# Transposes by DMA, a down product one tile later, and two passes moved to ScalarE in the last feed-forward phase

### What does this kernel compute?

```python
def _L1_ffn_ref(x, gate_w, gate_b, val_w, val_b, out_w, out_b):   # D_MODEL 512, HIDDEN 2048
    def bit_linear(x, w, b):
        gamma_x = jnp.clip(jnp.max(jnp.abs(x), axis=-1, keepdims=True), 1e-05, None)
        scale_x = 127.0 / gamma_x
        x_dq = jnp.clip(jnp.round(x * scale_x), -128.0, 127.0) / scale_x
        gamma_w = jnp.clip(jnp.mean(jnp.abs(w)), 1e-05, None)
        w_dq = jnp.clip(jnp.round(w / gamma_w), -1.0, 1.0) * gamma_w
        return jnp.einsum('bsd,hd->bsh', x_dq, w_dq) + b
    gate = jax.nn.silu(bit_linear(x, gate_w, gate_b))
    val = bit_linear(x, val_w, val_b)
    return bit_linear(gate * val, out_w, out_b)
...
x = x + _L1_ffn_ref(_layernorm(x, axis=-1), ...)
```

### What was edited?

It acts in phase d only (`crossbar=True`, and with biases `skew=True`). The rounded input and the rounded hidden activation are transposed by DMA from the sync queue, SBUF to SBUF, instead of by TensorE and ScalarE; the first input tile and the last hidden tile keep the old way. The down product of tile n runs in tile n+2, between the two halves, into the upper half of another PSUM area. ScalarE normalises the input from the third tile on, with a bias that GpSimd makes, and ScalarE rounds the second half of the hidden activation to bf16. The core of the diff, regrouped by engine:

```diff
+    skew = crossbar and biased
-    xqT = t.sb("xqT", [P, KC, P], BF16)
+    xq_f = xn if crossbar else t.sb("xq_f", [P, D])
+    xqTs = [t.sb(f"xqT{i}", [P, KC, P], BF16) for i in range(1 + crossbar)]
-    y_ps = y_T if biased else area[1][:, 0:D]
+    y_ps = area[3][:, D:2 * D] if skew else y_T if biased else area[1][:, 0:D]
+    LO = H2 // P
...
+        def turn_x(n):                                   # sync
+            sp.wait_ge(ln["xq"], n + 1)
+            if n > 1:
+                sp.wait_ge(full["up"], 2 * (n - 1))
+            sp.dma_start_transpose(xqT_of(n)[:, :, :], xq[:, :]).then_inc(turned["x"], 16)
+        def turn_hq(n):
+            if n > 0:
+                sp.wait_ge(full["y"], n)
+            sp.wait_ge(hs["hq"], n + 1)
+            sp.dma_start_transpose(hqT[:, 0:LO, :], hq[:, 0:LO * P]).then_inc(turned["lo"], 16)
+            sp.wait_ge(hs["hq1"], n + 1)
+            sp.dma_start_transpose(hqT[:, LO:HC, :], hq[:, LO * P:width]).then_inc(turned["hi"], 16)
+        def crossbar_tile(n, k):
...
+            row = n - 2 if skew else n - 1
+            if 0 <= row < NT:
+                sp.wait_ge(done["y"], row + 1)
+                sp.dma_start(out_t[row], y[:, :]).then_inc(stored, 16)
...
+            if n + 3 < NT:
+                load_x(n + 3)
+            if front and not (skew and n == NT - 1):
+                turn_hq(n)
+            if prep:
+                turn_x(n + 2)
...
+        def crossbar_front(n, k):                        # tensor
...
+                for half_no in range(2):
+                    for w, a, name in ((w_gate, 0, "gate"), (w_up, 1, "up")):
...
+                        if skew and n > 1 and (half_no, a) == (1, 1):
+                            pe.wait_ge(done["y"], n - 1)
...
+                        products(half_no, w, a, xqT_of(n)).then_inc(full[name], 1)
+                    if skew and half_no == 0 and n > 1:
+                        pe.wait_ge(done["up"], 2 * n)
+                        last_product(n - 2)
...
+        def crossbar_tile(n, k, between):                # scalar
...
+                for half_no in range(2):
...
+                        act.activation(hid(gate, half_no), hid(gate, half_no), ACT.Silu).then_inc(hs["silu"], 1)
...
+            if skew and prep:
+                act.wait_ge(ln["nb"], n + 3)
+                act.wait_ge(ln["xq"], n + 2)
+                act.activation(xn[:, :], x_ln[:, :], ACT.Identity, bias=nbias[:, :], scale=rstd[:, :]).then_inc(ln["xn"], 1)
+            if front:
+                act.wait_ge(hs["inv"], n + 1)
+                for half_no in range(2):
+                    act.activation(hid(h, half_no), hid(h, half_no), ACT.Identity, bias=magic, scale=h_inv[:, :]).then_inc(hs["hq_f"], 1)
+                if not (skew and n == NT - 1):
+                    act.wait_ge(hs["hq_f"], 2 * n + 2)
+                    if n > 0:
+                        act.wait_ge(turned["hi"], 16 * n)
+                    act.activation(hid(hq, 1), hid(h, 1), ACT.Identity, bias=minus_magic).then_inc(hs["hq1"], 1)
+            if prep:
+                quantise_x(n + 2, 2)
...
             pool.tensor_tensor(r[:, :], v[:, :], half, ALU.pow).then_inc(chain["rstd"], 1)   # gpsimd
+            if skew:
+                pool.wait_ge(chain["rstd"], n)
+                pool.tensor_scalar(nbias[:, :], mom[:, 0:1], r[:, :], -1.0, ALU.mult, ALU.mult).then_inc(chain["nb"], 1)
...
-                for half_no in range(2):
+                for half_no in range(1 if crossbar else 2):
                     pool.wait_ge(hs["hq_f"], 2 * n + half_no + 1)
-                    if half_no == 0 and k > 0:
+                    if crossbar and k > 0:
+                        pool.wait_ge(turned["lo"], 16 * n)
+                        pool.wait_ge(turned["hi"], 16 * n)
+                    elif half_no == 0 and k > 0:
                         pool.wait_ge(full["hqT"], n)
...
+        def skewed_tile(n):                              # vector
+            front, _, _, next_x, prep = parts(n)
+            if front:
+                gate_up_biased(n, 0, n)
+            if n > 1:
+                y_row(n - 2)
+            if n > 0:
+                dequant_h(n - 1, n > 1)
+            if not front:
+                y_row(n - 1)
+                return
+            gate_up_biased(n, 1, n)
+            h_max_of(n, 0)
+            if prep:
+                x_moments(n + 2)
+            h_max_of(n, 1)
+            h_chain(n)
+            if next_x:
+                dequant_x(n + 1)
+            if prep:
+                x_scale(n + 2, 2)
...
```

More of the change, by code:

```diff
@@ L715, in ffn_phase @@
         HELD.pop("softmax_attention")(t, lambda area, ident, up_free: ffn_program(
-            nc, d, t, width, biased, ternary, src, dst, w_scale, area, ident, up_free))
+            nc, d, t, width, biased, ternary, src, dst, w_scale, area, ident, up_free, crossbar=True))
         return
@@ L722, in ffn_phase, with ffn_program @@
     HELD["ffn"] = t, ffn, lambda sp: store_last(sp, last_rows), last_rows
-def ffn_program(nc, d, t, width, biased, ternary, src, dst, w_scale, area, ident=None, up_free=None):
+def ffn_program(nc, d, t, width, biased, ternary, src, dst, w_scale, area, ident=None, up_free=None, crossbar=False):
+    skew = crossbar and biased
     HC = width // P
@@ L749, in ffn_program @@
     half, eps, magic, minus_magic, carrier = (consts[:, i:i + 1] for i in range(5))
-    x_ln, xn, xq_f = (t.sb(n, [P, D]) for n in ("x_ln", "xn", "xq_f"))
+    x_ln, xn = (t.sb(n, [P, D]) for n in ("x_ln", "xn"))
+    xq_f = xn if crossbar else t.sb("xq_f", [P, D])
     xq = t.sb("xq", [P, D], BF16)
-    xqT = t.sb("xqT", [P, KC, P], BF16)
+    xqTs = [t.sb(f"xqT{i}", [P, KC, P], BF16) for i in range(1 + crossbar)]
+    nbias = t.sb("nbias", [P, 1]) if skew else None
     stats_moments = t.sb("stats", [P, 8])
@@ L764, in ffn_program @@
         y, ynT = t.sb("y", [P, D]), t.sb("ynT", [P, KC, P])
-    full = t.sems("full", "xqT ynT gate up hqT_lo hqT y")
-    done = t.sems("done", "xqT ynT gate up hqT_lo hqT_hi y")
+    full = t.sems("full", "xqT gate up hqT_lo hqT y" + (" ynT" if not biased else ""))
+    done = t.sems("done", "xqT gate up hqT_lo hqT_hi y" + (" ynT" if not biased else ""))
+    turned = t.sems("turned", "x lo hi") if crossbar else None
     loaded = t.sems("loaded", "const bias x res gate up down")
     init_done, ident_ready = t.sem("init_done"), t.sem("ident_ready")
-    ln = t.sems("ln", "stats mom var rstd xn max step inv dq xq_f xq")
+    ln = t.sems("ln", "stats mom var rstd xn max step inv dq xq_f xq" + (" nb" if skew else ""))
     lny = t.sems("lny", "stats mom var rstd yn") if not biased else None
-    hs = t.sems("h", "prod max top step inv dq hq_f hq silu")
-    res_ready = t.sem("res_ready")
-    stored, storedT = t.sem("stored"), t.sem("storedT")
+    hs = t.sems("h", "max top step inv dq hq_f hq" + (" prod silu" if biased else "") + (" hq1" if crossbar else ""))
+    res_ready = t.sem("res_ready") if biased else None
+    stored, storedT = t.sem("stored"), t.sem("storedT") if not biased else None
     x_t = src.rearrange("(t p) n -> t p n", p=P)
@@ L782, in ffn_program, with xqT_of @@
     y_T = area[2][:, D:2 * D]
-    y_ps = y_T if biased else area[1][:, 0:D]
+    y_ps = area[3][:, D:2 * D] if skew else y_T if biased else area[1][:, 0:D]
+    LO = H2 // P
+    def xqT_of(n):
+        return xqTs[n % 2 if crossbar else 0]
     def x_area(n):
@@ L793, in run @@
             for n in range(NT + 1):
+                tile(n, n)
+            return
+        if crossbar:
+            for n in range(B_LOOP_END):
                 tile(n, n)
@@ L832, in load_rest, with load_x @@
             load_weights(2, "down", w_down)
+        def load_x(n):
+            sp.wait_ge(ln["xn"], n)
+            sp.dma_start(x_ln[:, :], x_t[n]).then_inc(loaded["x"], 16)
+        def turn_x(n):
[11 more added lines that the diff above has]
+        def crossbar_tile(n, k):
+            front, mid, late, _, prep = parts(k)
+            if n == 0:
+                load_x(2)
+            if late:
+                sp.wait_ge(done["ynT"], n - 1)
+                sp.dma_start(d["xnT"][n - 2], ynT[:, :, :]).then_inc(storedT, 16)
+            row = n - 2 if skew else n - 1
+            if 0 <= row < NT:
+                sp.wait_ge(done["y"], row + 1)
+                sp.dma_start(out_t[row], y[:, :]).then_inc(stored, 16)
+            if n == 0 or row >= 0:
+                if row + 1 < NT:
+                    sp.dma_start(x_res[:, :], x_t[max(row + 1, 0)]).then_inc(loaded["res"], 16)
+            if skew and n == NT:
+                sp.wait_ge(done["y"], NT)
+                sp.dma_start(out_t[NT - 1], y[:, :]).then_inc(stored, 16)
+            if n == 0:
+                turn_x(1)
+            if n + 3 < NT:
[4 more added lines that the diff above has]
+                turn_x(n + 2)
         def tile(n, k):
             front, mid, late, _, prep = parts(k)
+            if crossbar:
```

(237 more changed lines are left out.)

### Where does the old version spend its time?

The page is one execution under the profiler, slowest core; times in us unless marked ns, Lnnn a source line. Parts: engine busy times, 40 slices in busy tenths (PEclk is TensorE's granted clock), DMA queues, the critical chain, the costliest instruction groups (busy, mean ns, idle before and its releaser), DMA issues.

```text
span 1751.5 us, 29464 instructions
## 1 busy us (share of the span) xinstructions
PE 1670.3 (95%) x9988; PEld 1352.9 (77%) x9988; DVE 1283.5 (73%) x2805; ACT 1043.4 (60%) x2094; POOL 835.9 (48%) x870
## 2 busy tenths in 40 slices
PE   7999999899888999999999999999999999889997
PEld 6999999655456888988889888888888888744443
DVE  4333666488677687797878878778787777789996
ACT  4654555366566566675656656656576565556665
POOL 1111111255466546365453644635546354358886
PEclk9999999899998999999999999999999999899999
DMA  8754666522443211214212123131223311232121
GB/s 291 280 233 188 239 248 259 212 90 96 141 135 137 85 61 53 92 49 152 66 61 84 49 86 133 49 97 48 74 71 121 97 48 64 87 132 73 55 73 43
DMA packets 94082, 203.67 MB, mean 116 GB/s; under 512 B 8336, under 2 KB 42128, under 8 KB 89616
## 3 DMA queue, kind: packets, MB, share of 16 engines
q1 hardware_dynamic: 93968, 202.22, 33.0%
HBM read 157.23 MB, written 44.96 MB: 115 GB/s over the span
## 4 chain that ended last, share of the span: by engine, by line
PE 52%; DVE 7%; POOL 6%; issue 3%; ACT 1%; DVEq 0%; POOLq 0%
PE c_A L65 17%; PE c_D L65 8%; PE c_C L65 5%; PE c_B L65 5%; PE c_B L1468 3%; POOL d_h L1067 2%; PE c_C L1468 2%; PE c_C L1459 2%; PE c_D L1459 2%; PE d_ps L882 2%; PE c_A L1459 2%; PE c_B L1459 1%; DVE d_up L1136 1%; POOL d_x_res L1074 1%; DVE d_gate L1133 1%
## 5 line engine op out<-in xcount | busy, mean ns | idle before, releaser
L1635 ACT ACTIVATE c_probs<-c_probs,c_n_bias,c_q_scale 128x384 f32<-128x384 f32 (+1 forms) x256 | 192.5, 754 | 173.8 <-DVE c_n_bias L1903 172.0
L1774 POOL TENSOR_TENSOR c_k_sse<-c_k_ss,c_consts 128x2 f32<-128x2 f32 x64 | 12.5, 195 | 444.1 <-DVE c_k_ss L1858 444.0
L1914 DVE TENSOR_SCALAR c_probs<-c_probs,c_p_inv 128x384 f32<-128x384 f32 (+1 forms) x256 | 104.7, 452 | 4.6
L65 PE MATMUL c_D<-c_wq_hi,c_xnT_hi 128*128 128x512 f32 x256 | 105.8, 413 | 0.0
L65 PE MATMUL c_D<-c_wq_hi,c_xnT_lo 128*128 128x512 f32 x256 | 100.5, 392 | 0.0
L65 PE MATMUL c_D<-c_wq_lo,c_xnT_hi 128*128 128x512 f32 x256 | 99.8, 390 | 0.0
L1854 DVE TENSOR_TENSOR c_oT_lo<-c_A,c_oT_hi 128x512 fp32r<-128x512 f32 x64 | 44.2, 691 | 73.6 <-ACT c_oT_hi L1649 73.4
L65 PE MATMUL c_A<-c_probsT_hi,c_v_hi 128*128 128x512 f32 x224 | 89.5, 399 | 0.0
L65 PE MATMUL c_A<-c_probsT_lo,c_v_hi 128*128 128x512 f32 x224 | 89.0, 397 | 0.0
L65 PE MATMUL c_A<-c_probsT_hi,c_v_lo 128*128 128x512 f32 x224 | 88.9, 397 | 0.0
L1762 POOL TENSOR_TENSOR c_q_rows<-c_q_a,c_q_b 128x512 f32<-128x512 f32 x64 | 82.9, 1295 | 6.9 <-POOL c_q_b L1758 3.8
(11 more groups left out here) (301 smaller groups left out, 5866.9 us busy)
## 6 DMA issues: line engine op xcount, KB each, us to landing
a_ffn_raw<-in_ffn_w SPq DMA_DIRECT2D x8, 3072.0 KB, 17.2
a_ffn_raw<-in_ffn_w SPq DMA_DIRECT2D x8, 2496.0 KB, 10.7
c_raw_xn<-xnT SPq DMA_DIRECT2D x64, 256.0 KB, 3.3
c_raw_ctx<-in_ctxT SPq DMA_DIRECT2D x32, 512.0 KB, 4.8
c_x_res<-xw SPq DMA_DIRECT2D x32, 512.0 KB, 3.7
xw<-c_y SPq DMA_DIRECT2D x32, 512.0 KB, 3.2
ffn_ternary<-a_ffn_out SPq DMA_DIRECT2D x4, 1536.0 KB, 15.2
ffn_ternary<-a_ffn_out SPq DMA_DIRECT2D x4, 1248.0 KB, 8.1
```

The source lines that it names most:

```text
L65: mm = pe.matmul(out, a, b, start=(k == 0), stop=(k == n - 1))
L1635: ins = act.activation(probs[:, u, j, 0:kb * P], probs[:, u, j, 0:kb * P], ACT.Exp, bias=n_bias[:, u, j:j + 1], scale=q_scale[:, u // 2, h ...
L1914: ins = dve.tensor_scalar(row, row, p_inv[:, u, j:j + 1], None, ALU.mult)
```

### What were the times without the change?

| what | value |
|---|---|
| time, median of 3 runs | 1754.28 us (1751.76 to 1756.39) |
| the profiled execution's own time | 1753.26 us |
| its span in the profile | 1751.5 us |
| busy share over the span | PE 95%, VectorE 73%, ScalarE 60%, GpSimd 48% |
| a steady stretch of phase d, 1630 to 1680 us: busy of 50 us | PE 47.27, VectorE 45.45, GpSimd 43.48, ScalarE 33.27 |
| granted TensorE clock in that stretch | 1.00 of full speed |

### What did the forecast say?

The prediction took a ring through ScalarE, GpSimd and VectorE to bound the last phase's tile. ScalarE's added rounding lengthens it: 14 x 0.55 = 7.7 us on 1754.3 us gives 1762 us, range 1752 to 1776.

### What happened to the run time?

New time over old: 1.0067, so slower.

The changed kernel takes 1766.7 us (median of 5 runs, 1765.37 to 1768.06), the kernel before 1755.42 us in the runs taken with it: a ratio of 1.0067, 95% interval 1.0053 to 1.0081, slower by about 11 us. The predicted time was 1762 us with a range of 1752 to 1776.

A forecast was written before the change was run, and what follows sets the result against it.

The forecast's parts named there:

- The ring through ScalarE and GpSimd: Last phase: ScalarE's scaling, rounding and silu, GpSimd's two products, VectorE's step back; said to set the 12.32 us tile.
- The added pass: Half the hidden rounding, on ScalarE between scaling and input rounding: about 1.05 us, 0.52 us of it filling a wait.
- A tile grows by 0.55 us, 14 tiles by 7.7 us: Last phase: 0.53 us from ScalarE's added rounding, 0.55 us with the normalising's bias a little late, over 14 tiles.
- GpSimd's relief: About 2.0 us of rounding taken off GpSimd per tile, claimed to become idle time.
- the evictions: PSUM evictions taken off ScalarE, claimed to lie in time when ScalarE waits anyway.
- the normalising: 0.54 us moved from VectorE to ScalarE, claimed to fall in ScalarE's wait before the scale arrives.
- The DMA transposes are hidden: Roughly nine of a tile's thirteen microseconds were claimed available before the next down product lacks them; slower ones only add.
- The strongest way to the other side: Added pass overlaps better, VectorE sets about 12.0 us per tile: 1750 us; faster by over 0.3% given 0.16.

### Why the prediction came out near in time, and which of its steps failed

The kernel became slower by 0.67% (1766.7 against 1755.42 us), and two things in the change make it slower. One is the place of the input's DMA transpose in the sync queue, behind the two of the hidden activation: issuing it first, and nothing else, brought the kernel from 1766.7 to 1762.03 us. The other is ScalarE's added rounding of half the hidden activation: with the queue's order mended, giving that half back to GpSimd brought it from 1762.03 to 1755.27 us, 0.11% over the kernel before, at the edge of what was measured. Which of the two is larger is not settled: the medians give 4.7 and 6.8 us, the tiles of the profiled runs 7.9 and 4.1 us. The forecast of 1762 us, 1752 to 1776, rested on the rounding alone.

- **The ring through ScalarE and GpSimd sets the tile.** True of ten of fifteen tiles in the changed kernel, where the period is exactly that ring: 6.04 us from the scaling pass to GpSimd's two products, 4.66 us for the products, 1.92 us back, 12.62 us in all. It was not so in the kernel before. There GpSimd's second gate-times-up product (it makes one for each half of the columns) waited about 0.2 us for the last up half, which came to it through TensorE's transposes of the hidden activation, its up products and VectorE; the ring through ScalarE was second by that much.
- **The added pass lengthens the way through ScalarE by about 0.53 us, after filling a wait of 0.52 us.** Right: 6.04 us against 5.53 us, and no wait left. The pass takes 1.15 us, of which the next one overlaps 0.1 us.
- **A tile grows by 0.55 us, 14 tiles by 7.7 us.** The term was mis-sized: a plain tile grew by 0.30 us (12.62 against 12.32). The forecast held GpSimd's two products at 4.87 us, but 0.2 us of that was the second one's wait. The last up half comes as long after the scaling pass as before (7.91 us against 7.89 us), the first product 0.51 us later, so the wait is gone, the products take 4.66 us, and only 0.3 us of the lengthening is left.
- **GpSimd's relief is idle time; the evictions had lain in ScalarE's idle time; the normalising fits into it.** Right, the last with nothing to spare. GpSimd idles 2.83 us before the products, waiting for the silu. ScalarE still waits over 4 us before normalising, which ends just as the scaling pass can start, and the scaling pass follows the step as closely as before.
- **The DMA transposes are hidden, with nine of thirteen microseconds to spare.** This step failed. The sum counted from the hidden activation to its down product and left out the input, whose transpose stands behind the other two in the same queue. The two of the hidden activation hold the queue for 1.23 and 1.34 us, and the input's lands 2.5 us after its own issue. TensorE idled about 2 us for it in most tiles, and in five of fifteen its clock then fell (0.67 granted over one pair of products, 5.15 us for 3.46 us of work); those periods were 13.85 to 14.90 us, some 8 us more in all than five plain ones. Nine matmuls on data that nothing uses, put before the wait, with the transposes as late as ever, brought the kernel from 1766.7 to 1763.06 us and thirteen of fifteen periods to 12.62 to 12.90 us: in the changed kernel it is mostly the clock that costs.
- **The strongest way to the other side, a pace of 12.0 us set by VectorE, with the output sum between the halves.** It did not come in the changed kernel: VectorE was busy 41.19 us of 50. With both costs undone it nearly did: nine of fifteen tiles took 12.1 to 12.4 us, and in all twelve steady ones TensorE waited 0.9 to 2.0 us with its last up product for just that output sum. So what the change saved on TensorE and GpSimd did not become time: the up half came no earlier, 7.87 us after the scaling pass in a typical tile.

That the time came out near the forecast is in part luck: the term for the rounding was too large, and another of some 8 us in the profiled run was missing. The two causes also hide each other: giving the half rounding back to GpSimd alone made the kernel slower, 1770.71 us, because that half then reached the queue later and the input's transpose with it.

The Trainium skill, page "VectorE: DVE Perf Modes", section "The three transpose paths", puts a 128x128 bf16 block at 390 ns on TensorE and 1309 ns by DMA. The traces agree in direction but not in size: for the four blocks of an input tile TensorE took 0.39 us and ScalarE's copy 0.59 us, where the DMA took 2.5 us from issue to landing. Per block that is less than the page's figure by either way, and the traces decide here.

### What carries over to other kernels?

When work is moved to the engine with the lowest busy share, look at where its list is full, not at the share: ScalarE was busy 60% of the span, yet the new pass of 1.15 us fell where it had only 0.52 us to spare. Where an instruction waits for two paths, read which of them comes last before pricing either: here they were 0.2 us apart, and the one that the change was to relieve came no earlier. When several transfers share a queue, the one that the next matmuls wait for goes first, and the time that each holds the queue counts as well as its landing. A wait of TensorE that costs nothing by itself can still cost through the clock; read the granted clock of the products behind it, and undo suspects together as well as one by one.

### What did the runs show that was not expected?

A DMA transpose held the sync queue for about 1.2 to 1.35 us in nearly all cases, whether of 512 or of 1024 columns, and now and then for longer, up to 2.61 us; a plain transfer in phase d held it for 0.33 to 0.59 us, with one of 1.33 us. The same idle time before a product, 1.99 us in two neighbouring tiles, left the granted clock at 1.00 in one and at 0.67 in the other.
